# A graph attention kernel: masks and clearing redistributed in the last chunk, and an earlier load of the own rows

**Profile.** One profiled execution on the slowest core, in us unless ns is written; L12 is line 12 of the kernel. 1 busy time (PEld: TensorE's weight loads), 2 busy tenths in 40 slices (PEclk: granted clock), 3 DMA queues, 4 the chain that ended last, 5 costly groups with the idle time before them and its releaser, 6 DMA issues.

```text
span 1098.7 us, 23956 instructions
## 1 busy us (share of the span) xinstructions
PE 757.9 (69%) x6169; PEld 558.1 (51%) x6170; DVE 849.3 (77%) x3481; ACT 578.5 (53%) x1790; POOL 768.8 (70%) x825
## 2 busy tenths in 40 slices
PE   2467755377748678656465678876586589877996
PEld 1235632165526466523233566664464377766886
DVE  7988788888987578888787666568788856736988
ACT  4544822355545456533343565555275358765775
POOL 3377777777777777777777777777777777777402
PEclk9999955587857778755555787786697589988999
DMA  9998999999599796769485997986878797739844
GB/s 315 354 381 318 319 379 362 385 361 357 143 311 332 231 315 183 253 206 293 120 283 165 383 333 231 363 254 206 277 223 223 259 297 237 211 95 373 314 133 117
DMA packets 205805, 299.25 MB, mean 272 GB/s; under 512 B 19399, under 2 KB 144550, under 8 KB 205574
## 3 DMA queue, kind: packets, MB, share of 16 engines
q1 hardware_dynamic: 156292, 152.29, 44.8%
q10 hardware_dynamic: 24386, 92.86, 23.6%
q0 software_dynamic: 25024, 52.90, 13.6%
HBM read 162.73 MB, written 135.26 MB: 271 GB/s over the span
## 4 chain that ended last, share of the span: by engine, by line
POOL 34%; DVE 23%; PE 20%; issue 16%; DVEq 3%; DMA 3%; ACT 1%; SPq 0%; POOLq 0%; ACTq 0%
POOL ordered_rows L580 33%; PE psum L926 9%; DVE junk L1160 4%; DVE ring L1004 3%; PE psum L889 2%; DVE chosen L1183 2%; PE psum L840 2%; DVE zed L1192 2%; DVE row_parts L1154 2%; PE psum L812 2%; DVE bits L1127 1%; DVEq L345 1%; DMA back<-ordered_rows 1%; DVE acc L1234 1%; PE psum L835 1%
## 5 line engine op out<-in xcount | busy, mean ns | idle before, releaser
L580 POOL DMA_INDIRECT ordered_rows<-feed,dest x782 | 752.2, 962 | 272.0 <-issue 235.7
L926 PE MATMUL psum<-back,hots 128*128 128x129 f32 x2240 | 351.0, 317 | 25.2 <-DVE hots L1265 17.6
L926 PEld LDWEIGHTS psum<-back,hots 128*128 128x128 f32 x2240 | 316.0, 223 | 62.1 <-issue 60.6
L736 ACT ACTIVATE apart<-lanes,back 128x128 bf16<-128x128 bf16 x498 | 160.4, 389 | 254.8 <-PE psum L926 201.1
L690 ACT ACTIVATE feed<-feed 128x128 f32<-128x128 f32 (+1 forms) x784 | 239.8, 388 | 2.6 <-issue 0.3
L1160 DVE SCALAR_TENSOR_TENSOR junk<-feed,psum 128x128 bf16<-128x128 f32 x784 | 197.9, 280 | 0.7 <-DVE group_rows L1014 0.3
L835 PE MATMUL psum<-base_parts,pick 64*128 64x400 bf16 x196 | 70.2, 451 | 102.1 <-DVE chosen L1183 99.5
L889 PE MATMUL psum<-score_parts,place_hot 128*128 128x50 bf16 x2352 | 94.7, 201 | 58.5 <-issue 17.3
L1239 DVE TENSOR_TENSOR acc<-acc,psum 128x387 f32 (+1 forms) x109 | 60.7, 557 | 94.7 <-PE psum L926 50.3
L682 ACT ACTIVATE feed<-leaky 128x8 f32<-128x8 f32 (+2 forms) x98 | 20.5, 209 | 213.5 <-DVE leaky L1197 213.1
L889 PEld LDWEIGHTS psum<-score_parts,place_hot 128*128 128x128 bf16 x2352 | 88.3, 107 | 86.4 <-issue 78.3
(11 more groups left out here) (156 smaller groups left out, 749.0 us busy)
## 6 DMA issues: line engine op xcount, KB each, us to landing
back<-ordered_rows ACTq DMA_DIRECT2D x130, 528.0 KB
ordered_rows<-empty SPq DMA_DIRECT2D x15, 3696.0 KB, 18.2
feed<-in_edge_attr SPq DMA_DIRECT2D x97, 512.0 KB, 7.8
place_rows<-places SPq DMA_DIRECT2D x98, 256.0 KB, 4.6
ordered_rows<-empty ACTq DMA_DIRECT2D x5, 3696.0 KB, 18.5
ordered_rows<-feed,dest POOLq DMA_INDIRECT x782
back<-ordered_rows SPq DMA_DIRECT2D x10, 528.0 KB
self_part<-acc ACTq DMA_DIRECT2D x1, 3234.0 KB, 15.3
```

The costliest lines, as they stand in the source:

```text
L580: pool.indirect_dma_start(out=ordered, out_offset=bass.IndirectOffsetOnAxis(ap=dest[:, n:n + 1], axis=0), in_=feed[:, n * ROW:(n + 1) * RO ...
L736: act.activation(apart[:, v * P:(v + 1) * P], lanes[:, :], ACT.Abs, bias=tags[:, u, PLACE:PLACE + 1], scale=-1.0).then_inc(apart_done, 1)
L926: last = pe.matmul(psum[:, bass.ds(outs[u], FEAT + 1)], hots[:, hot_buffer(k) * GT + u, :], back[:, n:n + FEAT + 1], start=False, stop=u = ...
```

**Starting point.**

- median of 3 runs: 1101.77 us (1100.7 to 1102.7)
- profiled execution: 1100.45 us, span 1098.7 us
- busy share of the span: PE 69%, PEld 51%, DVE 77%, ACT 53%, POOL 70%
- chunk 4's first read-back issued, landed: 987.26, 993.29 us
- chunk 5's steps on PE: about 1041.9 to 1071.1 us
- L740 ACT ACTIVATE hots<-apart, 128x256: 0.42 us
- L603 POOL TENSOR_TENSOR, 128x384 f32: 1.0 us
- end of the span: 1098.7 us

**Computes.**

```python
def reference(x, src, dst, edge_attr_128, L0_gnn_a, L0_gnn_a_2):
    ...
        src = edge[0]
        edge_h = jnp.concatenate([x[src], edge_embed], axis=1)
        edge_m = jnp.einsum('ef,of->eo', edge_h, a)
        powers = -jax.nn.leaky_relu(edge_m @ a_2[0], negative_slope=ALPHA)
        edge_e = jnp.exp(powers)
        e_rowsum = jax.ops.segment_sum(edge_e, src, num_segments=n_nodes)
        e_rowsum = jnp.where(e_rowsum == 0.0, 1e-12, e_rowsum)
        h_prime = jax.ops.segment_sum(edge_e[:, None] * edge_m, src, num_segments=n_nodes)
        return h_prime / e_rowsum[:, None]
    edge_index = jnp.stack([src, dst])
    h = jnp.maximum(_layernorm(x, axis=-1), 0.0)
    x = x + _L0_gnn_ref(h, edge_index, edge_attr_128, L0_gnn_a, L0_gnn_a_2)
    return x
```

**Modification.** In chunk 5 VectorE makes five masks in place of six, POOL two and ScalarE one in place of two; ScalarE clears all three banks of a set in place of two, and the matmul of zeros is left out there. SyncE loads the own rows once the rows that use the same buffer have been scattered, ahead of chunk 4's first read-backs instead of behind them.

```diff
--- before.py
+++ after.py
@@ -174,7 +174,12 @@
 
 def dve_hots(c):
 
-    return 6 if c >= FULL else 4
+    return 5 if c > FULL else 6 if c == FULL else 4
+
+
+def act_hots(c):
+
+    return 1 if c > FULL else GT - dve_hots(c)
 
 
 def hot_buffer(k):
@@ -300,14 +305,14 @@
             weights_step weights_copied consts_done stats_done mean_done var_done std_done
             self_done self_copied self_saved parts_done acc_zero
             edge_dots place_hot_done chosen_done extra_set piece_read zed_done node_scores leaky_done prob_done tagged
-            dve_hot apart_done act_hot step_done rest_cleared relu_done dots_done first_rows selfT_done selfT_copied self_scaled pool_added rest_zero acc_done inv_done scaledT_done scaledT_copied
+            dve_hot apart_done pool_hot act_hot step_done rest_cleared relu_done dots_done first_rows selfT_done selfT_copied self_scaled pool_added rest_zero acc_done inv_done scaledT_done scaledT_copied
             out_ready self_added result_done final_loaded kept_done stored""".split()
         (a_loaded, src_loaded, pool_set, released, landed, fed, vec, hots_made, totals_done, totals_read, rows_known, sums_done, tiles_done, bases_done, rank_ready, rank_picked, rank_summed, row_bits, dest_done,
          place16_done, first_done, started_done, pairs_done, table_done, place_made, placeT_done, placeT_copied, place_stored,
          weights_step, weights_copied, consts_done, stats_done, mean_done, var_done, std_done,
          self_done, self_copied, self_saved, parts_done, acc_zero,
          edge_dots, place_hot_done, chosen_done, extra_set, piece_read, zed_done, node_scores, leaky_done, prob_done, tagged,
-         dve_hot, apart_done, act_hot, step_done, rest_cleared, relu_done, dots_done, first_rows, selfT_done, selfT_copied, self_scaled, pool_added, rest_zero, acc_done, inv_done, scaledT_done, scaledT_copied,
+         dve_hot, apart_done, pool_hot, act_hot, step_done, rest_cleared, relu_done, dots_done, first_rows, selfT_done, selfT_copied, self_scaled, pool_added, rest_zero, acc_done, inv_done, scaledT_done, scaledT_copied,
          out_ready, self_added, result_done, final_loaded, kept_done, stored) = (sem(n) for n in names)
         x_sem = [sem(f"x{n}") for n in range((WINDOWS - 1) // X_PART + 1)]
         load_sem = [sem(f"load{k}") for k in range(RG)]
@@ -353,7 +358,7 @@
 
         def aparts(c, S):
 
-            return (S - FIRST_STEP[c]) * (GT - dve_hots(c)) + sum(NSTEPS[d] * (GT - dve_hots(d)) for d in range(c))
+            return (S - FIRST_STEP[c]) * act_hots(c) + sum(NSTEPS[d] * act_hots(d) for d in range(c))
 
         def scatters(k, c):
 
@@ -493,9 +498,11 @@
                     sp.wait_ge(step_done, S - RG + 1)
                     sp.dma_start(back_g[:, k:k + 1, :], ordered_g[bass.ds(S, 1), :, :].rearrange("g p r -> p g r")).then_inc(back_sem[k], 16)
 
-            start_chunk(LAST - 1)
+            for k in range(RG):
+                sp.wait_ge(scattered[k], 16 * GT * (ROUNDS - 1))
             sp.wait_ge(self_saved, 16)
             sp.dma_start(own_rows, own[:, :, 0:FEAT]).then_inc(final_loaded, 16)
+            start_chunk(LAST - 1)
             start_chunk(LAST)
 
             out_w = out[0:(WINDOWS - 1) * P, :].rearrange("(w p) f -> p w f", p=P)
@@ -596,6 +603,17 @@
                     scatter_round(r, r % 2)
                     r += 1
 
+            for S in range(FIRST_STEP[LAST], STEPS):
+                k, u0 = S % RG, dve_hots(LAST)
+                pool.wait_ge(pool_set, 25)
+                u1 = GT - act_hots(LAST)
+                pool.wait_ge(step_done, S - 1)
+                pool.wait_ge(back_sem[k], 16 * (S // RG + 1))
+                tags = back_g[:, k, :].rearrange("p (u r) -> p u r", r=ROW)
+                for u in range(u0, u1):
+                    pool.tensor_scalar(hots[:, hot_buffer(k) * GT + u, :], lanes[:, :], tags[:, u, PLACE:PLACE + 1], None,
+                                       ALU.is_equal).then_inc(pool_hot, 1)
+
             pool.wait_ge(final_loaded, 16 * FINAL_LOADS)
             for n in range(1, FIN_UNITS, 2):
                 at = slice(NW * n, NW * n + NW)
@@ -730,7 +748,8 @@
                 if not isinstance(S, int) or S > 0:
                     act.wait_ge(act_hot, S)
                 tags = back_g[:, k, :].rearrange("p (u r) -> p u r", r=ROW)
-                n, mine = dve_hots(c), GT - dve_hots(c)
+                mine = act_hots(c)
+                n = GT - mine
                 for u in range(n, GT):
                     v = u - n
                     act.activation(apart[:, v * P:(v + 1) * P], lanes[:, :], ACT.Abs, bias=tags[:, u, PLACE:PLACE + 1],
@@ -742,8 +761,9 @@
                 if c >= FULL and FULL_STEP + ADD_LAG <= S:
 
                     act.wait_ge(acc_done, S - ADD_LAG + 1)
-                    act.copy(psum_sets[:, S % 2, 1:, 0:PER_BANK * (FEAT + 1)],
-                             empty[:, 0, 0:2 * PER_BANK * (FEAT + 1)].rearrange("p (b f) -> p b f", b=2)).then_inc(rest_cleared, 1)
+                    first = 1 if c == FULL else 0
+                    act.copy(psum_sets[:, S % 2, first:, 0:PER_BANK * (FEAT + 1)],
+                             empty[:, :, 0:PER_BANK * (FEAT + 1)].to_broadcast([P, 3 - first, PER_BANK * (FEAT + 1)])).then_inc(rest_cleared, 1)
 
             def paired(c, s, k, turn, more, g, of):
 
@@ -910,14 +930,17 @@
                     pe.wait_ge(acc_done, S - 1)
                 if isinstance(S, int) and S == 0:
                     pe.wait_ge(rest_zero, 1)
-                pe.matmul(psum_sets[:, bass.ds(S % 2, 1), 0, 0:PER_BANK * (FEAT + 1)], zeros[:, 0:P], zeros[:, :],
-                          start=True, stop=False, skip_group_check=True)
+                if c <= FULL:
+                    pe.matmul(psum_sets[:, bass.ds(S % 2, 1), 0, 0:PER_BANK * (FEAT + 1)], zeros[:, 0:P], zeros[:, :],
+                              start=True, stop=False, skip_group_check=True)
                 for u in range(GT):
                     if u == 0:
                         pe.wait_ge(dve_hot, S + 1)
                         if c >= FULL and S >= FULL_STEP + ADD_LAG:
                             pe.wait_ge(rest_cleared, S - ADD_LAG - FULL_STEP + 1)
-                    if u == dve_hots(c):
+                    if u == dve_hots(c) and c > FULL:
+                        pe.wait_ge(pool_hot, (S - FIRST_STEP[c] + 1) * (GT - dve_hots(c) - act_hots(c)))
+                    if u == GT - act_hots(c):
                         pe.wait_ge(act_hot, S + 1)
                     if u == GT // 2:
                         if more:
```

**Estimate beforehand.** The prediction took chunk 5 to be bound by a two-step loop of addition, clear and step. Its +0.7 us for chunk 5 and -0.3 us for the own rows led to 1102.1 us, range 1099.6 to 1104.6.

**After the run.** The kernel needs nearly the same time, 0.31% more.

The changed kernel takes 1104.72 us (median of 12 runs, 1103.17 to 1106.66) against 1101.53 us for the kernel before (12 runs, 1099.48 to 1102.7). The ratio is 1.0031, with a 95% interval of 1.0022 to 1.0040: slower by about 3.2 us, where +0.3 us was forecast. Timed a second time beside the kernel before, the ratio was 1.0020 (1.0011 to 1.0028).

A forecast was written before the change was run, and what follows sets the result against it.

The forecast's parts named there:

- +0.7 us for chunk 5: Chunk 5's twelve steps: net cost taken from +1.6 us for a longer loop and about -1.3 us coming back.
- -0.3 us for the own rows: Chunk 4's first read-back, 6.03 us, no longer shares its queue with the own rows: at most half a microsecond shorter.
- the other outcome it described: Own rows had slowed the first read-back by 2 us, clear stays hidden, 0.1 us a step kept: about 1098.8 us; faster 0.18.
- The clear becomes the limit: Chunk 5's two-step loop: addition 1.37, gap 0.03, clear 1.10, 0.22 to first matmul: 2.72 us in place of 2.45.
- What spaced the steps before: Chunk 5: a two-step loop of VectorE's addition 1.37 us, masks 0.95 us and TensorE's step, 4.84 us for two steps.
- What the removed zero matmul is worth: Chunk 5: removal takes 0.27 us per step out of the chain, but is not wholly gain because the clear grows.
- about -1.3 us comes back: Chunk 5: the amount returned if steps that wait last 2.05 us instead of 2.27 us.
- +1.6 us for the longer loop: Chunk 5: 0.27 us more per two steps, +1.6 us over twelve steps.
- POOL's masks: ready in time: Chunk 5: POOL's two masks, bounded by the 1.0 us of its 384-column operation, are ready before the sixth matmul.

**Why the prediction was wrong in size, and where its mechanism held.**

The forecast was 1102.1 us, +0.3 us, with a range of 1099.6 to 1104.6; the measured median was 1104.72 us, against 1101.53 us before. The forecast's terms were +0.7 us for chunk 5 and -0.3 us for the own rows. (On 1101.77 us they add up to 1102.2, and not 1102.1; the other outcome it described, 2 us and twelve times 0.1 us less, to 1098.6, and not 1098.8.)

**Main cause.** ScalarE's clear of three PSUM banks, 1.13 us, stands in series behind VectorE's addition, 1.37 us, and each step of TensorE waits for the clear of the set that it writes. Before, the longest thing behind the addition was VectorE's masks, 0.95 us, beside a two-bank clear of 0.81 us. In the profiles two steps now take 5.19 us in place of 4.84, and chunk 5, twelve steps, takes 31.05 us in place of 29.10: +1.95 us. With the three-bank clear alone (the masks as before) chunk 5 took 31.05 us; with the new split of the masks alone 29.11; with the early load of the own rows alone 28.98; with every three-bank clear done twice 38.49.

**The clear becomes the limit: right.** The loop was foreseen as addition, gap, clear and 0.22 us to the first matmul, 2.72 us; it measured 2.77 us (1048.58 to 1051.35). The clear was estimated at 1.10 us and took 1.13. The Trainium skill, page "ScalarE: Activation LUTs", section "What ACT_TABLE_LOAD costs", gives an activation one element per lane and cycle at 1.2 GHz. By that page 387 more columns are an estimated 0.32 us; the trace of the clear, a copy of zeros, agrees: 1.131 - 0.807 = 0.324 us.

**What spaced the steps before: half right.** The forecast named the loop over VectorE's addition and masks. TensorE's own work was as long, 4.79 of the 4.84 us for two steps, and the masks added 0.07 us. So masks made 0.13 us shorter (0.82 us in place of 0.95) could gain next to nothing: with the new split alone chunk 5 took 29.11 us.

**What the removed zero matmul is worth: right.** The forecast gave its 0.27 us a step no gain of its own. It left TensorE's work and came back as waiting: TensorE waited 3.7 us for ScalarE in chunk 5, where it had waited for no clear.

**The step that failed: "about -1.3 us comes back", and so "+0.7 us".** The sum had +1.6 us for the longer loop and took 0.9 us of it back, on the view that steps which wait at their start might last 2.05 us in place of 2.27. They did not: ten of the twelve steps of chunk 5 last 2.26 to 2.42 us in the kernel after. What lengthens a step is not the wait by itself. In the ten, TensorE pauses between the fourth and the fifth of eight products, where the next step's addresses are loaded into its registers. The other two, the seventh and the last, load none there and last 2.05 us, though they waited as long (0.42 and 0.40 us). In the kernel before, too, these two are the only steps of chunk 5 that begin after a wait and last 2.05 us. With these loads two products later in chunks 4 and 5, most steps of the kernel before last 1.98 to 2.10 us, chunk 5 takes 28.14 us in place of 29.10, and the kernel is 2.4 us faster. With the three-bank clear and late loads chunk 5 falls from 31.05 to 30.02 us, by 1.03 us. The discount was real as a price, but the change left the loads where they were and did not earn it. Without it the term is +1.6 us, close to the +1.95 us measured.

**The own rows, -0.3 us: wrong, though small.** The load moved into the idle stretch (transfers at a 0.76 share there, 0.24 before) and disturbed nothing, as foreseen, but the first read-back did not shrink beyond its scatter: it took 5.51 to 6.20 us in three profiles with the early load, and 4.67 to 6.17 us in ten without it. With the early load alone the kernel stood at a ratio of 1.0001 (0.9992 to 1.0011).

**POOL's masks: ready in time, as foreseen.** Two take 1.2 us and start while VectorE adds; TensorE never waited for them.

**What stays open.** The forecast missed by 2.9 us (+0.3 against +3.2 us). The term for chunk 5 accounts for some 1.25 us of this and the own rows for 0.3 us; the cause of about 1.2 us is open, and without it the time would have been near 1103.5 us, inside the range. Timed beside the kernel before a second time, the change had a ratio of 1.0020 (1.0011 to 1.0028), 1.2 to 3.1 us of loss, after 1.0031 (1.0022 to 1.0040), 2.4 to 4.4 us. Chunk 5's 1.95 us lies within the second and 0.5 us below the first. The masks and the clear without the own rows gave 1.0023 (1.0012 to 1.0033), the clear alone 1.0025 (1.0010 to 1.0039); both allow 1.95 us, but all four ratios lie above the 1.0018 that 1.95 us make. In the profiles chunk 4's first read-back was issued at 990.68 and 990.58 us with the change; the unchanged kernel had it at 987.26 and at 989.40 us, so 2.1 of the 3.4 us arise without a change. A further cost of about 1 us ahead of chunk 5 is neither shown nor excluded: the masks alone gave 1.0015 (1.0006 to 1.0024) and, a second time, 1.0005 (0.9997 to 1.0014); unused POOL operations of that form added to the kernel before gave 1.0005 (0.9996 to 1.0014).

**What to carry to other kernels.**

When buffers alternate, find the loop that brings one back (produce, drain, clear, produce) and price every link in series: work taken off the busiest engine is worth nothing if it lengthens that loop. Do not take a gain for a duration that varies between steps before knowing why it varies: here the short steps were those without register loads among their matmuls, and the change did nothing about those loads. A matter as small as where register loads stand among the matmuls was worth 2.4 us (ratio 0.9978, 0.9969 to 0.9986), more than the 1.95 us that the longer clear cost in chunk 5.

**What the runs showed of the hardware.**

- Loading eight addresses into TensorE's registers between the fourth and fifth of eight f32 products makes it pause there. In the kernel after, ten steps of chunk 5 with such loads last 2.26 to 2.42 us, and the two without them 2.05 us, though these waited 0.42 and 0.40 us; with the loads between the sixth and seventh most steps of the kernel before last 1.98 to 2.10 us. A step that has not waited can hide the loads (1.98 us in the chain of work that ended last in the kernel before), but does not always: four of that kernel's last steps took 2.13 to 2.22 us in this chain with no wait ahead of them. What decides that is not shown.
- POOL's scatters are the same instruction at the same pace, 0.96 us each and 0.30 us apart, but 18 to 37 of the 782 in a profile take 1.02 to 1.28 us; in the first profiles of before and after the sum over all differs by 3.3 us (752.2 and 755.5 us). This is a good part of the scatter between executions, since chunk 4 starts when the scatters of its groups have landed: the first read-back was issued at 987.26 us with the smaller sum and at 990.68 us with the larger. Why some take longer is not shown.
- POOL's comparison of a 128x128 bf16 tile with one value a row, f32 out, takes 0.60 us; VectorE's additions beside it stay at 1.37 us.
- Behind chunk 5, the granted clock stayed at 1.00 (2.4 GHz) in most profiles. In three (unused POOL operations, the change a second time, late loads with the new split of the masks) it fell to 0.50 (1.2 GHz) for some 3 us, which makes a mean of 0.76 over 7 us. Before the fall TensorE had stood idle for some 1.5 us, while VectorE made the last addition; but it had done so in the profiles at 1.00 too, so the cause is not shown. With the fall the time from the last addition to the end was 28.3 to 28.4 us in place of 27.5, with the same work.
